# Attention over an image with relative positions on one core: earlier one-hots, split w work, and a moved tile

## The edit

The one-hot rows are loaded at stage 9 into `o` instead of at stage 12 into `raw`, and the copies read them there. The second pair's offsets are computed one stage sooner, and the loads and stores of both first pairs are placed anew. VectorE splits head 0's w ahead of the first maxima and head 1's behind the first five, instead of all four halves ahead; the second buffer's one-hot copies move from stage 14 to 17. The first four tiles of pair two stand ahead of the first local scores, and their maxima ahead of VectorE's wait for the end of the projection. In the loop, step 2 loses its tile at place 9 and step 6 gets one at place 8.

```diff
-                ((0, 'c1'), (2, 't1'), (6, 't1'), (8, 'c2'), (9, 't1')),
+                ((0, 'c1'), (2, 't1'), (6, 't1'), (8, 'c2')),
...
-                ((0, 't0'), (2, 't1'), (4, 't0'), (6, 't1')),
+                ((0, 't0'), (2, 't1'), (4, 't0'), (6, 't1'), (8, 't0')),
...
-        BEHIND_OFFS = {18: 3}
+        BEHIND_OFFS = {17: 3}
...
-        CHUNKS_AT = (2, 9)
+        CHUNKS_AT = (2, 8)
...
             def load_hots():
+                sp.wait_ge(k_local_done, 1)
...
-                    sp.dma_start(raw[part, :], one_hots[row:row + WS]).then_inc(hots_in, 16)
+                    sp.dma_start(o[part, :], one_hots[row:row + WS]).then_inc(hots_in, 16)
...
+                if g == 9:
+                    load_hots()
+                if g == QK - 1:
+                    store_h(1, 1, 0)
                 if g == QK:
                     wait_for(sp, "w_qk")
                     load_max_operands(0, 0)
-                    load_hots()
                     load_h_high(0, 0)
...
-                if g in (QK, QK + 2):
-                    s = (g - QK) // 2
-                    dve.wait_ge(hots_in, 16 * 4)
+                if g in (QK, QK + 5):
+                    if g == QK:
+                        wait_for(dve, "w_qk")
+                        dve.wait_ge(hots_in, 16 * 4)
                     for e in range(2):
-                        nc.vector.tensor_copy(k_max[s][own[1], e, :], raw[own[1], :]).then_inc(max_hots, 1)
-                if g == QK + 1:
-                    wait_for(dve, "w_qk")
-                    for e in range(2):
-                        for half in range(2):
-                            w_low(0, 0, e, half)
+                        nc.vector.tensor_copy(k_max[int(g > QK)][own[1], e, :], o[own[1], :]).then_inc(max_hots, 1)
+                if g == QK + 2:
+                    w_low(0, 0, 0, 0)
+                    w_low(0, 0, 0, 1)
                 if g >= EARLY_TILES:
...
                         first_max(t)
+                if g == EARLY_TILES:
+                    w_low(0, 0, 1, 0)
+                    w_low(0, 0, 1, 1)
...
-            wait_for(dve, "all")
             for t in range(AHEAD):
                 row_max(1, t)
+            wait_for(dve, "all")
...
             transpose_max(0)
+            pe.wait_ge(max_hots, 4)
+            for t in range(AHEAD):
+                max_tile(1, 1, t)
             pe.wait_ge(max_done, TILES)
...
             local_scores(0, 0, 0)
-            pe.wait_ge(max_hots, 4)
...
-            for t in range(AHEAD):
-                max_tile(1, 1, t)
```

More of the change, by code:

```diff
@@ L646, in step_ahead @@
                     sp.dma_start(o[:, 0:2 * P], local_hots).then_inc(local_hots_in, 16)
-                if g == 5:
                     store_h(0, 0, 0)
-                if g == 7:
+                if g == 6:
                     store_h(0, 0, 1)
                     store_w(0, 0)
+                if g == 7:
+                    shift_h(0, 0, 0)
                 if g == 8:
-                    shift_h(0, 0, 0)
-                if g == 9:
                     shift_h(0, 0, 1)
                     load_w(0, 0)
+                if g == 9:
+                    load_hots()
+                if g == QK - 1:
+                    store_h(1, 1, 0)
                 if g == QK:
@@ L659, in step_ahead @@
                     load_max_operands(0, 0)
-                    load_hots()
                     load_h_high(0, 0)
-                if g == QK + 1:
-                    store_h(1, 1, 0)
-                    load_crossed(0, 0)
-                if g == QK + 2:
                     store_h(1, 1, 1)
                     store_w(1, 1)
+                if g == QK + 1:
+                    shift_h(1, 1, 0)
+                if g == QK + 2:
+                    shift_h(1, 1, 1)
+                    load_crossed(0, 0)
+                if g == QK + 3:
                     load_local(0, 0)
-                if g == QK + 3:
-                    shift_h(1, 1, 0)
                     load_w_high(0, 0)
                 if g == QK + 4:
-                    shift_h(1, 1, 1)
                     sp.wait_ge(w_lo_done, 4)
                     load_w(1, 1)
+                    load_max_operands(1, 1)
                 if g == QK + 5:
-                    load_max_operands(1, 1)
-                if g == QK + 6:
                     load_h_high(1, 1)
@@ L877, in copy_w_hots @@
                 for e in range(2):
-                    nc.scalar.activation(k_biased[s][own[1], e, :], raw[own[0], :], ACT.Identity).then_inc(w_hots, 1)
+                    nc.scalar.activation(k_biased[s][own[1], e, :], o[own[0], :], ACT.Identity).then_inc(w_hots, 1)
             if stage is not None:
@@ L1090, in pair @@
                         low(1, 1)
-                        tiles(1)
                         offs_rest(2)
@@ L1104, in pair @@
                     elif kb == 6:
-                        tiles(4)
+                        tiles(5)
                         if before(n, NIT - 1):
```

## The program it belongs to

```python
qkv = x @ qkv_w.T + qkv_b                       # x: group-normalised
rel_h_attn = jnp.einsum('bnhwc,hkc->bnhwk', q5, rel_h)
rel_w_attn = jnp.einsum('bnhwc,wkc->bnhwk', q5, rel_w)
bias = (rel_h_attn[..., :, None] + rel_w_attn[..., None, :]).reshape(Bb, NH, L, L)
scores = jnp.einsum('bnqd,bnkd->bnqk', q, k) * scale + bias
out = jnp.einsum('bnqk,bnkd->bnqd', softmax(scores), v)
return x_in + (out @ proj_w.T + proj_b)
```

## Where the time went without the edit

| | before |
|---|---|
| time, median of 3 | 3880.78 us (3877.53 to 3881.78) |
| the profiled execution | 3880.06 us, its span 3878.3 us |
| mean granted TensorE clock | 0.996 |
| TensorE busy | 3814.5 us (98%) |
| VectorE, ScalarE, GpSimd busy | 52%, 53%, 43% |
| TensorE busy, 1400 to 2400 us | 997.93 of 1000 us |
| TensorE busy, 1200 to 1225 us | 17.77 of 25 us |
| TensorE busy, 1246 to 1262 us | 10.99 of 16 us, granted clock 0.68 |
| chain that ended last | TensorE 94%, ScalarE 3%, VectorE 1%, DMA 1% |

### Its profile

The page is one execution under the profiler, slowest core; times in us unless marked ns, Lnnn a source line. Parts: engine busy times, 40 slices in busy tenths (PEclk is TensorE's granted clock), DMA queues, the critical chain, the costliest instruction groups (busy, mean ns, idle before and its releaser), DMA issues.

```text
span 3878.3 us, 48324 instructions
## 1 busy us (share of the span) xinstructions
PE 3814.5 (98%) x17552; PEld 2548.0 (66%) x17552; DVE 2019.3 (52%) x2720; ACT 2042.8 (53%) x2004; POOL 1664.8 (43%) x675
## 2 busy tenths in 40 slices
PE   6999999999998999999999999999999999999999
PEld 5888988988887555555555555555555555548887
DVE  5222132132114666666676677667666666763333
ACT  3211121121114777777777777777777777751111
POOL 1000000000000777777777777777777777750000
PEclk9999999999999999999999999999999999999999
DMA  6243233233236677776776767777677766745554
GB/s 208 94 147 146 97 141 142 103 134 146 105 124 169 135 156 154 159 158 154 156 154 151 154 152 158 155 154 163 153 156 154 153 153 151 154 130 179 191 192 159
DMA packets 508712, 581.14 MB, mean 150 GB/s; under 512 B 290236, under 2 KB 342844, under 8 KB 502776
## 3 DMA queue, kind: packets, MB, share of 16 engines
q1 hardware_dynamic: 487104, 553.05, 54.7%
q10 hardware_dynamic: 21432, 25.81, 2.6%
HBM read 312.15 MB, written 277.59 MB: 152 GB/s over the span
## 4 chain that ended last, share of the span: by engine, by line
PE 94%; ACT 3%; DVE 1%; DMA 1%; issue 1%; POOL 0%; SPq 0%; ACTq 0%; DVEq 0%; POOLq 0%
PE ps_qkv L373 20%; PE ps_s L1204 18%; PE ps_o L1218 16%; PE aux L1166 11%; PE ps_qkv L385 10%; PE ps_y L1375 10%; PE ps_s L1186 4%; PE aux L1144 1%; ACT prob L892 1%; ACT offs L771 1%; PE aux L1237 1%; PE aux L1145 1%; PE aux L1172 0%; DMA x_raw<-x_t 0%; DMA out_slots<-qkv_w_t 0%
## 5 line engine op out<-in xcount | busy, mean ns | idle before, releaser
L757 POOL TENSOR_TENSOR prob_sum<-prob_sum,prob 128x1024 f32<-128x1024 f32 x570 | 1424.4, 2522 | 139.1 <-ACT prob L892 138.9
L981 DVE TENSOR_REDUCE half_max<-aux 128x1 f32<-128x512 f32 x1504 | 1029.5, 687 | 503.5 <-PE aux L1166 500.4
L892 ACT ACTIVATE prob<-ps_s 128x1024 f32<-128x1024 f32 x768 | 781.4, 1025 | 423.2 <-PE ps_s L1204 417.7
L1218 PE MATMUL ps_o<-prob,v 128*64 128x512 f32 x3072 | 743.6, 605 | 0.0
L1166 PE MATMUL aux<-shared 128*128 128x512 f32 x1504 | 641.1, 427 | 3.7 <-DVE half_max L981 2.3
L1204 PE MATMUL ps_s<-q_pair,k_crossed 128*128 128x512 f32 x1536 | 486.0, 397 | 0.0
L1204 PE MATMUL ps_s<-q_biased,k_biased 128*128 128x512 f32 x1536 | 478.7, 393 | 0.0
L373 PE MATMUL ps_qkv<-x_hi,w_hi_qk 128*128 128x512 f32 x1152 | 449.9, 391 | 10.1 <-issue 9.2
L737 POOL MEMSET offs<- 128x128 f32 x1 | 0.2, 204 | 1055.6 <-DVE x_lo L307 1055.6
L373 PE MATMUL ps_qkv<-x_hi,w_lo_qk 128*128 128x512 f32 x1152 | 449.3, 390 | 0.0
L373 PE MATMUL ps_qkv<-x_lo,w_hi_qk 128*128 128x512 f32 x1152 | 449.2, 390 | 0.0
(11 more groups left out here) (91 smaller groups left out, 4293.6 us busy)
## 6 DMA issues: line engine op xcount, KB each, us to landing
q_hi_d<-out_slots SPq DMA_DIRECT2D x96, 256.0 KB, 2.1
q_lo_d<-out_slots SPq DMA_DIRECT2D x96, 256.0 KB, 2.4
k_hi_d<-out_slots SPq DMA_DIRECT2D x96, 256.0 KB, 2.1
k_lo_d<-out_slots SPq DMA_DIRECT2D x96, 256.0 KB, 2.3
v_d<-out_slots SPq DMA_DIRECT2D x128, 192.0 KB, 2.1
q_pair<-q_hi_d SPq DMA_DIRECT2D x48, 512.0 KB, 5.0
q_pair<-q_lo_d SPq DMA_DIRECT2D x48, 512.0 KB, 6.8
h_d<-offs SPq DMA_DIRECT2D x96, 256.0 KB, 3.5
```

The lines of the kernel that those rows point to most:

```text
L757: nc.gpsimd.tensor_tensor(prob_sum[:, e, :], prob_sum[:, e, :], prob[:, e, kb % SLOTS, :], ALU.add).then_inc(sums[e], 1)
L892: nc.scalar.activation(prob[:, e, kb % SLOTS, :], ps_s[:, e, :], ACT.Exp).then_inc(exp_done, 1)
L981: nc.vector.reduce_max(half_max[:, t:t + 1], aux[:, BANK[t] * HALF:(BANK[t] + 1) * HALF], AX_X).then_inc(max_done, 1)
L1218: mm = nc.tensor.matmul(ps_o[own[e], cols], v[s][:, kb, own[e]], prob[:, e, kb % SLOTS, cols], start=(kb == 0), stop=(kb == KB - 1))
```

## Timing with the edit

Faster: a run takes 0.52% less time than it did.

The changed kernel takes 3859.38 us (median of 4 runs, 3858.29 to 3861.53) against 3880.55 us (3877.53 to 3881.78) before: a ratio of 0.9948, with a 95% interval of 0.9937 to 0.9960. It is 21.2 us faster, which is clear of the noise, and the forecast was 3861 us.

A forecast was written before the change was run, and what follows sets the result against it. TensorE was taken to bound the kernel nearly everywhere; 3880.8 us less 8.5 us for the passage and 12 us for the loop made 3860 us. The prediction was 3861 us, range 3849 to 3873 us.

The forecast's parts named there:

- The loop: Every pair of the loop: moving step 2's tile from behind the value matmuls gives 0.25 us, times 47 pairs 12 us.
- The passage: From the projection to the attention: shorter waits, a better clock and four tiles filling a wait give 8.5 us together.
- The first wait: Ahead of the first early tiles, 3.6 us for one-hot copies: w's high part on ScalarE still holds about half.
- The second wait: Ahead of the first early tiles, 3.7 us for a maximum behind four w splits: 2.5 us go, later stall about 1 us.
- The clock: Right behind the early tiles' waits, granted clock 0.86 over 21 us: most of the about 3 us lost goes.
- Pair two's four tiles into the wait for the maxima's load: In the passage, these tiles fill the 2.3 us wait they used to stand behind: 2.5 us gained.
- The strongest way to the other side: Step 6's fifth maximum comes late for the transposition, about 0.7 us in each of 47 pairs: 33 us lost, 3893 us.

## Review

### Why the prediction was right

The kernel went from 3880.55 to 3859.38 us, forecast 3861 us. The main cause is the move of one maxima tile in each of 47 pairs: with that move alone the kernel took 3868.45 us against 3879.81 us, 11.4 us less. The second cause is the passage from the projection to the attention: with its part alone the kernel took 3872.41 us, 7.4 us less. TensorE is busy 998 of 1000 us in the loop, so a tile's place there counts by what it takes from TensorE.

- **The loop, forecast 12 us at 0.25 us a pair: right, 0.26 us a pair, with some luck in the size.** The single gaps that the forecast stood on gave only 0.11 us (0.44 us for the tile behind the value matmuls less at most 0.33 us for one ahead of them), and it took 0.25 us on the grounds that part of the 0.33 us is there without a tile, and that VectorE is less loaded. The first ground held: step 2, which lost the tile, became 0.43 us shorter, and step 6, which got it, only 0.23 us longer. Putting step 4's fifth tile behind its value matmuls, with nothing else changed, made that step 0.20 us longer and the kernel 10.5 us slower than the changed one, so it is the place that costs. The second ground did not: step 3 did become 0.07 us shorter, 3.2 of the 12.1 us, but VectorE finished the maximum that TensorE waits for there 2.13 us behind the local scores before and after alike. TensorE's tile came 0.10 us earlier all the same; by the code it has one semaphore less to wait for, and no run tests whether that is the cause.
- **Which tile was moved matters as much as where to.** With step 2's tile ahead of its last two score matmuls (place 6) moved, instead of the one behind its value matmuls (place 9), the kernel took 3888.28 us, 8.5 us slower than before: step 2 stayed at 6.375 us, as that tile had stood in the 3.01 us between two parts of the offsets, and step 6 paid 0.23 us. The forecast did not need this and did not see it.
- **The passage, forecast 8.5 us: right in size, 7.4 us by the times** (8.6 us by the traces of before and after, which add 2.0, 4.7 and 1.8 us, 0.2 us of it the loop's). Two executions of the same passage differ by about 1 us, so the two figures agree.
- **The first wait, for the one-hot copies, forecast to fall by half as ScalarE's high part of w would hold the first tile: the size was about right, the reason wrong.** The wait went from 3.6 to 2.1 us, but the profile names a transfer, the load of the shifted offsets, as what ended it. ScalarE had finished w's high part at 1216.07 us, 1.2 us ahead of the first tile (1217.29 us), so without that transfer the wait would have been about 0.9 us, by this estimate.
- **The second wait, for the first maxima, forecast to lose 2.5 of 3.7 us with a stall of about 1 us from the other splits: the stall was right, the gain larger.** The 3.7 us wait went whole: the waits for early maxima fell from 4.3 to 1.9 us, 1.0 us of which is the stall, and none of the others was over 0.3 us. The credit is misplaced, though: with all splits ahead of the maxima again and the one-hots early, no such wait was over 0.3 us and the transposition came 0.5 us sooner. The early one-hots did it.
- **The clock, forecast to give back most of 3 us: only partly borne out.** Over the 21 us behind the waits the granted clock went from 0.86 to 0.95. But two other runs with the old passage had 0.92 and 0.94 there, and four others with the new one 0.96 to 1.00. The means, 0.91 and 0.98, make 1.5 us over 21 us, so an estimate of 1 to 2 us is what can be put down to the change; the work in that stretch is not quite the same, as all of it comes earlier after the change.
- **Pair two's four tiles into the wait for the maxima's load, forecast 2.5 us: right, a little less.** With the tiles put back behind the local scores, the first scores came 7.26 us after the transposition instead of 5.10 us, and pair two 53.96 us after it instead of 52.10 us: 2.2 and 1.9 us. The wait itself was 2.3 us.
- **The strongest way to the other side, a late fifth maximum that holds the transposition 0.7 us in every pair (3893 us), did not come about, though one view of the profile seems to show it.** After the change TensorE's waits name VectorE's maximum ahead of the transposition's weight load, and did not before. The view of waits of the weight loads, 1400 to 3380 us (total us, times, longest us), of the changed kernel and of the one before:

```profile
PEld aux L1174 <- DVE mx L988: 34.9, 43, 0.8
```

```profile
PEld aux L1172 <- issue: 34.1, 42, 0.8
```

The timeline of one step 6 shows that it cost nothing:

```profile
2304.49 1.94 PE L1220 MATMUL ps_o<-prob,v 128*64 128x512 f32 x8
...
2305.32 0.19 DVE L988 TENSOR_REDUCE mx<-half_max 128x16 f32<-128x32 f32 x1
...
2306.36 0.14 PEld L1174 LDWEIGHTS aux<-ident,mx 128*128 128x128 f32 x1 [0.81 <-DVE mx L988]
```

The same place in the kernel before:

```profile
2318.47 1.94 PE L1218 MATMUL ps_o<-prob,v 128*64 128x512 f32 x8
...
2320.34 0.14 PEld L1172 LDWEIGHTS aux<-ident,mx 128*128 128x128 f32 x1 [0.81 <-issue]
```

VectorE was done at 2305.51, 0.85 us ahead of the load, and the load starts 1.87 us behind the start of the value matmuls, exactly as before the change, when the same 0.81 us was put down to nothing. In the steps looked at, whatever stands behind the eight value matmuls starts 1.86 or 1.87 us after their start.

### What to carry to other kernels

On a saturated TensorE, look where a lone matmul stands among others of another shape: next to matmuls of its own shape it cost 0.22 us, alone between two other shapes 0.43 us, and 47 times that difference, about 10 us, was nearly half of this gain. Before moving work, ask whether it stands in the shadow of a wait that stays: taken from there it gives nothing, and costs its full price elsewhere. A releaser in the view of waits names who came last, not who held the engine; compare the distance with the same place in the kernel before.

### What the runs showed of the hardware

The local scores' weight load, 17 rows, was never hidden: in the steps looked at it starts with its own matmul, 0.43 to 0.44 us behind a 128x128 tile (0.56 to 0.58 us in step 3, where it waits for ScalarE) and 1.87 us behind the start of eight value matmuls, whatever came before those. A 128x128 tile behind the value matmuls starts 1.86 us after them too, so it puts its whole 0.43 us ahead of the local scores. Step 3 keeps such a tile in both kernels.

TensorE's granted clock fell in the passage in every run, with the old code and the new. From 1246 to 1262 us, behind the projection's last matmuls and among TensorE's waits for VectorE's maxima, it was 0.59 to 0.79, and the early tiles at the two levels, 2.4 and 1.2 GHz, took 0.39 and 0.63 us in the kernel before. Kernels with the same passage differed there by up to 0.11, and by one or two us in their start of pair two (in one run eight value matmuls of the first pair took 3.52 us instead of 1.94 us), so a change of this size in the passage is better read from the waits than from one execution's span.
